# Reordering the first loads, and merging small copies and matmul pairs in windowed attention, in an eight-core transformer layer

### Which function is being tuned?

```python
xn = _layernorm(x, axis=-1)
x = x + attn_block(xn) + moe(xn)

def attn_block(x):                    # residual inside
    xi = rmsnorm(x @ down_w + down_b, norm1_w)          # 1024 -> 512
    x1, x2 = xi[..., :256], xi[..., 256:]
    o1 = _branch(x1, 10, 5, ...)      # window, shift; 8 heads of 32
    o2 = _branch(x2, 20, 10, ...)
    x = x + concat([o1, o2]) @ up_w + up_b
    h = rmsnorm(x, norm2_w)
    return x + gelu(h @ ffn_w1 + ffn_b1) @ ffn_w2 + ffn_b2

def moe(t):                           # 8 experts, computed densely
    logits = silu(t @ rw1 + rb1) @ rw2 + rb2
    w = softmax over the two largest logits, 0 elsewhere
    return t + sum_e w[:, e] * (silu(t @ ew1[e] + eb1[e]) @ ew2[e] + eb2[e])
```

### Which lines change?

Three parts. The loads of the first four tiles of x are issued ahead of those of the constants, and the `QBS` scalings are recorded after them. In s5 one copy of a strided PSUM view takes the place of two copies. In s6 the two accumulating matmuls of a pair are recorded as one operation. In the norm of the down projection two local functions are unfolded into the loop, with the same operations in the same order.

```diff
-    for n in CS:
-        P.op("sync", (lambda d=CS[n], a=CN[n].ap(): y_.dma_start(d[:, :], a)),
-             wr=[rCS[n]], dma="dc_" + n)
+    def emit_const_loads():
+        for n in CS:
+            P.op("sync", (lambda d=CS[n], a=CN[n].ap(): y_.dma_start(d[:, :], a)),
+                 wr=[rCS[n]], dma="dc_" + n)
...
-    P.op("scalar", (lambda: s_.mul(QBS[:, 0:2], CS["qb1"][:, 0:2], QSCALE)),
-         rd=[rCS["qb1"]], wr=[rQBS])
-    P.op("scalar", (lambda: s_.mul(QBS[:, 2:4], CS["qb2"][:, 0:2], QSCALE)),
-         rd=[rCS["qb2"]], wr=[rQBS])
...
         for tc in range(4):
             p0s[tc][0]()
+        emit_const_loads()
+        P.op("scalar", (lambda: s_.mul(QBS[:, 0:2], CS["qb1"][:, 0:2], QSCALE)),
+             rd=[rCS["qb1"]], wr=[rQBS])
+        P.op("scalar", (lambda: s_.mul(QBS[:, 2:4], CS["qb2"][:, 0:2], QSCALE)),
+             rd=[rCS["qb2"]], wr=[rQBS])
...
-                def xi_sq(nt):
+                for nt in range(NNT):
...
-                for nt in range(NNT):
-                    xi_sq(nt)
-                    xi_norm(nt)
...
-                        for b2 in range(2):
-                            P.op("scalar", (lambda b2=b2: s_.copy(
-                                AVS[:, 240 * p2 + nj * b2: 240 * p2 + nj * b2 + nj],
-                                PE2[:, 128 * b2: 128 * b2 + nj])),
-                                rd=[rPEa], wr=[rAVS[p2]])
+                        P.op("scalar", (lambda: s_.copy(
+                            AVS[:, 240 * p2: 240 * p2 + 2 * nj], PE2s[:, 0:2, 0:nj])),
+                            rd=[rPEa], wr=[rAVS[p2]])
...
-                            for kc in range(2):
-                                P.op("tensor", (lambda kc=kc, mc=mc, pcol=pcol:
-                                     t_.matmul(
-                                         PE2[0:128, pcol: pcol + nj],
-                                         WPJ[:, 256 * kc + 128 * mc:
-                                             256 * kc + 128 * mc + 128],
-                                         AVS[:, 240 * p2 + nj * kc:
-                                             240 * p2 + nj * kc + nj],
-                                         start=(kc == 0), stop=(kc == 1))),
-                                    rd=[rWPJ, rAVS[p2]], wr=[rpe])
+                            blds = [
+                                (lambda kc=kc, mc=mc, pcol=pcol: t_.matmul(
+                                    PE2[0:128, pcol: pcol + nj],
+                                    WPJ[:, 256 * kc + 128 * mc:
+                                        256 * kc + 128 * mc + 128],
+                                    AVS[:, 240 * p2 + nj * kc: 240 * p2 + nj * kc + nj],
+                                    start=(kc == 0), stop=(kc == 1)))
+                                for kc in range(2)]
+                            P.op("tensor", blds, rd=[rWPJ, rAVS[p2]], wr=[rpe])
```

More of the change, by code:

```diff
@@ L266, in build_nc @@
     blk = blk_cm.__enter__()
-    XLD_EARLY = 4
-    _early_xld = []
-    for n in CS:
-        P.op("sync", (lambda d=CS[n], a=CN[n].ap(): y_.dma_start(d[:, :], a)),
-             wr=[rCS[n]], dma="dc_" + n)
+    def emit_const_loads():
+        for n in CS:
+            P.op("sync", (lambda d=CS[n], a=CN[n].ap(): y_.dma_start(d[:, :], a)),
+                 wr=[rCS[n]], dma="dc_" + n)
     for n in BRANCH_CONSTS:
@@ L582, in xi_sq @@
                             rd=[rSQ, rCS["onesb"]], wr=[rPS])
-                    P.op("scalar", (lambda nt=nt: s_.activation(
-                        RSTD[0:1, 0:512], PS[0:1, 0:512], AF.Ln,
+                    P.op("scalar", (lambda: s_.activation(
+                        RSTD[0:1, :], PS[0:1, 0:512], AF.Ln,
                         bias=CS["epsc"][0:1, 1:2], scale=1.0 / 512)),
@@ L587, in xi_sq @@
                     P.op("scalar", (lambda: s_.activation(
-                        RSTD[0:1, 0:512], RSTD[0:1, 0:512], AF.Exp, scale=-0.5)),
+                        RSTD[0:1, :], RSTD[0:1, :], AF.Exp, scale=-0.5)),
                         rd=[rRSTD], wr=[rRSTD])
@@ L593, in xi_sq @@
                         rd=[rRSTD, rCS["onesf"]], wr=[rPC])
-                def xi_norm(nt):
                     for c in range(4):
```

### What does the profiler show before the change?

How to read it: one execution, slowest core, us unless ns; L and a number is a source line. 1 busy time by engine, 2 the same in 40 slices (tenths; PEclk the granted TensorE clock), 3 DMA queues, 4 the chain that set the end, 5 groups by cost and what they waited for, 6 DMA issues and landing times.

```text
span 2969.6 us, 30448 instructions; the slowest of 8 cores (2956.1 to 2969.6 us)
## 1 busy us (share of the span) xinstructions
PE 2567.4 (86%) x11344; PEld 1120.4 (38%) x11344; DVE 559.0 (19%) x699; ACT 633.0 (21%) x1002; POOL 61.6 (2%) x80
## 2 busy tenths in 40 slices
PE   3665565666798896999999999999999999999999
PEld 1221332332243342444444444444444444444443
DVE  6012761762303210100100100100100110110001
ACT  2232233231120111121121122122122112112222
POOL 0000000000000001000000000000000000000000
PEclk9986555556698798999999999999999999999999
DMA  5220000002400009006005105204204303303011
GB/s 131 29 45 0 1 1 1 1 1 39 75 1 0 1 0 156 15 1 98 16 1 89 26 1 80 34 1 72 43 1 65 49 1 57 57 0 57 29 43 43
DMA packets 65621, 100.92 MB, mean 34 GB/s; under 512 B 4819, under 2 KB 40148, under 8 KB 65484
## 3 DMA queue, kind: packets, MB, share of 16 engines
q0 software_dynamic: 58080, 80.78, 17.8%
q1 hardware_dynamic: 7404, 18.20, 1.9%
HBM read 171.36 MB, written 8.39 MB: 61 GB/s over the span
## 4 chain that ended last, share of the span: by engine, by line
PE 84%; issue 7%; DVE 4%; DMA 2%; ACT 2%; SPq 0%; another core or an unknown queue 0%; POOL 0%; DVEq 0%; ACTq 0%; POOLq 0%
PE PF L1113 31%; PE PF L1094 29%; PE PF L1002 4%; PE PF L977 4%; PE PBF L673 3%; PE PF L688 3%; PE PF L381 2%; DMA WE<-e2w 1%; PE PBF L919 1%; PE PF L706 1%; PE PF L630 1%; PE PF L556 1%; PE PBF L342 1%; DVE H L966 1%; PE PF L897 1%
## 5 line engine op out<-in xcount | busy, mean ns | idle before, releaser
L1113 PE MATMUL PF<-WE,EHS 128*128 128x512 bf16 x4096 | 918.7, 380 | 29.6 <-DMA WE<-e2w 10.6
L1094 PE MATMUL PF<-XN,WE 128*128 128x512 bf16 x4096 | 891.1, 379 | 14.0 <-DMA WE<-e1w 13.3
L1101 ACT ACTIVATE EHS<-PF,c_eb1c 128x512 bf16<-128x512 f32 x512 | 351.9, 687 | 1348.8 <-PE PF L1094 1348.6
L1113 PEld LDWEIGHTS PF<-WE,EHS 128*128 128x128 bf16 x4096 | 390.5, 98 | 545.3 <-issue 101.1
L1094 PEld LDWEIGHTS PF<-XN,WE 128*128 128x128 bf16 x4096 | 401.0, 98 | 498.5 <-issue 18.4
L1131 DVE SCALAR_TENSOR_TENSOR S<-PF,WTM,S 128x1024 bf16<-128x1024 f32 x128 | 164.3, 1284 | 1687.3 <-PE PF L1113 1468.3
L673 PE MATMUL PBF<-c_idb,E 120*120 120x120 bf16 (+1 forms) x288 | 91.4, 317 | 52.8 <-DVE E L667 15.2
L977 PE MATMUL PF<-H,WF 128*128 128x512 bf16 x512 | 121.6, 403 | 6.7 <-ACT MID L984 6.7
L1002 PE MATMUL PF<-WF,MID 128*128 128x512 bf16 x512 | 116.0, 379 | 3.9 <-ACT MID L984 3.9
L688 PE MATMUL PF<-PTS,VT 120*32 120x120 bf16 x272 | 70.9, 261 | 35.7
L673 PEld LDWEIGHTS PBF<-c_idb,E 120*120 120x120 bf16 (+1 forms) x288 | 48.3, 168 | 93.4 <-issue 90.8
(11 more groups left out here) (129 smaller groups left out, 989.4 us busy)
## 6 DMA issues: line engine op xcount, KB each, us to landing
WE<-e1w POOLq DMA_DIRECT2D x32, 1024.0 KB, 37.8
WE<-e2w POOLq DMA_DIRECT2D x32, 1024.0 KB, 19.1
XST<-x SPq DMA_DIRECT2D x16, 512.0 KB, 3.5
out<-OST SPq DMA_DIRECT2D x16, 512.0 KB, 2.6
WF<-f1w POOLq DMA_DIRECT2D x1, 4096.0 KB, 30.2
WF<-f2w POOLq DMA_DIRECT2D x1, 4096.0 KB, 54.1
WR<-r1w POOLq DMA_DIRECT2D x1, 2048.0 KB, 16.6
WDOWN<-dw POOLq DMA_DIRECT2D x1, 1024.0 KB, 12.6
```

Of the source, the lines that this page charges most:

```text
L1094: (lambda m=m, nt=nt, k=k, ps=ps, slot=slot: t_.matmul(ps[:, 0:512], WE13[slot][:, k, 128 * m: 128 * m + 128], XN3[:, k, 512 * nt: 512 * n ...
L1101: P.op("scalar", (lambda e=e, m=m, ps=ps: s_.activation(EHS3[:, m, 0:512], ps[:, 0:512], AF.Silu, bias=CS["eb1c"][:, 16 * e + m: 16 * e + ...
L1113: lambda k=k, h2=h2, tcl=tcl, e=e, PEx=PEx: t_.matmul(PEx[0:128, 512 * h2: 512 * h2 + 512], EHS3[:, k, 128 * tcl: 128 * tcl + 128], WE23[: ...
```

### How long did it take before?

| | before |
|---|---|
| device time, median of 3 | 2969.2 us (2967.12 to 2969.53) |
| profiled execution, its own time | 2971.09 us |
| span of its slowest core (core 2) | 2969.6 us |
| mean granted TensorE clock, core 2 | 0.893 |
| TensorE matmul busy | 2567.4 us (86%), 11344 instructions |
| VectorE busy | 559.0 us (19%) |
| ScalarE busy | 633.0 us (21%), 1002 instructions |
| chain that ended last: PE | 84% |

### What happened to the run time?

The edit saved 0.94% of the run time.

The changed kernel takes 2942.8 us (median of 10 runs, lowest 2940.3) against 2969.7 us (median of 10, lowest 2967.1): a ratio of 0.9906, 95% interval 0.9895 to 0.9917, or 26.9 us less. The forecast was 2942 us.

What follows compares the result with a forecast made beforehand. The prediction took TensorE to set the pace of attention, and TensorE or VectorE to set both changed stages. It summed 24 us from attention and 3 us from the start to 27 us less, 2942 us, range 2930 to 2957.

Steps and rivals of the forecast that it cites:

- TensorE sets the pace: Attention: VectorE idles 3.81 us a tile for L630 and ScalarE 2.10 us for L688, so TensorE bounds the stage.
- The merged copy: Attention, s5: one ScalarE copy of 240 columns takes 0.35 us in place of 0.60, 0.25 us less a tile.
- The grouping: Attention, s6: grouping removes two TensorE self-waits, pitch 0.15 instead of 0.41 us, about 0.25 us each, 0.5 a tile.
- The allowance for pipeline fill: Attention: a little taken off the per-tile gains for pipeline fill, leaving 0.7 us over 34 full tiles, 24 us.
- The start: Kernel start: with x loaded first, VectorE's first normalisation starts near 22 us instead of 24.91, 3 us less.
- the small constants queueing behind 2 MB of x: Kernel start: constants of the QBS scalings, ahead of ScalarE's first Ln, land at perhaps 19 us instead of 14.75.
- The other side: Granted clock recovers later after attention, costing 30 us or more, constants landing past 22 us: 2976 us; chance of slower 0.02.

### Why was the prediction right, and where a term of it missed?

**The main cause.** TensorE sets the pace of attention, and in each of its 34 full tiles the change takes 0.87 us from one place in TensorE's work: between the products with V and the next tile's scores. There the kernel before made the second matmul of each of the two accumulating pairs of the projection wait for the semaphore of the first, and made all four wait for two ScalarE copies. With the pairs grouped alone, each recorded as one operation, the kernel took 19.1 us less, with the two copies merged alone 7.2 us less; together 26.3 us, against 27.3 us for the whole change. The attention stage shrank by 28.6 us in the median of the cores, from 440.55 to 411.95 us, and no other stage became shorter by more than the cores differ among themselves.

**That TensorE sets the pace: right.** VectorE's first operation of a tile waits for TensorE's score products before (3.81 us) and after (2.94 us), and one tile's turn is 0.87 us shorter. What was taken from TensorE there came through.

**The merged copy, forecast 0.25 us a tile, 8.5 us in all: right.** The copy of 240 columns takes 0.359 us where two of 120 took 0.60 with the gap between them, and TensorE's wait went from 0.95 to 0.70 us. With the merged copy alone the stage lost 8.1 us. The size could be read from the slope between two widths of the same kind of operation. 120 more columns cost 359 - 259 = 100 ns, 0.83 ns a column. The Trainium skill, "ScalarE: Activation LUTs", section "What ACT_TABLE_LOAD costs", gives 0.833 ns an element; the trace agrees.

**The grouping, forecast 0.5 us a tile, 17 us: right in mechanism, too small.** It gave 0.62 us in a tile's turn (from the first projection product to the next tile's first score product, 1.10 to 0.48 us) and 20.0 us of the stage when it was done alone. The estimate took its pitch without waits, 0.15 us, from the eight score products of 1.2 us, and rounded down. But those have one such wait among them, 0.29 us ahead of the fifth one's weight load, as their fifth product writes the PSUM bank of the first; four projection products and the step to the next tile take 0.48 us without a wait, 0.12 us each. The row of the wait itself had the answer: 0.31 us ahead of the second weight load, and there are two such waits a tile, 0.62 us. The allowance for pipeline fill was not needed either. That it is the wait was shown by recording the pairs of the changed kernel as separate operations again, with their increments but without the dependence: 2941.7 us, and an attention stage of 411.95 us, that of the whole change. The Trainium skill, "TensorE: Matmul & The Clock Gate", sections "Single matmul latency" and "Back-to-back issue gap", puts one matmul of N columns at the lower clock at (219 + N)/1.2 ns and back-to-back ones N/1.2 ns apart, which makes 283 and 100 ns at N = 120; by these figures waiting for a product to complete would thus cost an estimated 183 ns. The trace has 0.31 us, so here the wait for the semaphore costs more than that, and the measured number decides.

**The start, forecast 3 us: wrong, it gave nothing.** The forecast was that x, loaded first, lets the first normalisation start near 22 us instead of 24.9. With the order of the loads changed alone the kernel took 2969.9 us against 2970.7 (ratio 1.0000, 0.9988 to 1.0012), and the router began 0.25 us earlier in the median of the cores. The prediction named the small constants queueing behind 2 MB of x, with ScalarE's scalings ahead of the first Ln. That happens, but it left out a second load: x is through by about 12 us, and from 12 to 18 us of the changed kernel the DMA engines spend 93% of their time on the 1 MB of weights that GpSimd loads in its own queue; no run here moves that load, so what it adds to the constants' wait stays open. Two numbers were off. The constants landed at 20.3 us, not 19. And the base was read from the slowest core alone, where the first normalisation started at 24.9 us; over the eight cores it ranged from 21.2 to 24.9 with a median of 22.95 us, and the change only narrowed that to 22.1 to 23.6, median 22.55. What was left, 0.4 us, was gone by the time the router's weight load was issued (84.8 and 84.75 us), and the last of the cores began the router at 104.0 us before and at 104.3 us after. With the two scalings put behind the layernorm stage as well, the start did gain, 3.5 us of the whole; it stopped there because the 1 KB constant that the first Ln reads itself landed only at 17.9 us. So the early loads moved the wait from x to a constant.

**The two errors offset each other.** Forecast 24 us from attention and 3 from the start, 27 in all; measured 28.6 in the attention stage, none at the start, 27.3 in all. That the forecast of 2942 us came nearer to the measured 2942.8 than its terms did is luck.

**The other side.** The prediction's way to a slower kernel was a clock that recovers later. The granted clock was 0.50 to 0.55 in attention before and 0.50 to 0.52 after, and 0.98 and 1.00 in the stretch from 800 to 900 us. It didn't happen. Nor did the constants land past 22 us.

**What stays open.** In the median of the cores the up projection begins 28.4 us earlier, the experts 27.3 us, and the work ends 28.8 us earlier (27.6 us on the slowest core). From the up projection to the experts a core takes 396 to 405 us with or without the change, so differences of 1 us between these figures aren't explained by any run here.

**What the change leaves.** The two waits taken out are not the only ones of their kind. In the kernel before, each of the eight products with V is an operation of its own on one PSUM bank, and so is each of the eight transposes ahead of them; seven of each still have their weight load 0.30 to 0.31 us late, and so has the fifth score product, 0.29 us. Fifteen such waits are an estimated 4.5 us of a turn that takes 9.05 us after the change. VectorE's own work in a turn, six operations of 1.16, 1.14, 1.16, 1.15, 0.20 and 1.16 us, 6.0 us in all, would set the pace before all of that came through. No run here takes these waits out.

### What carries over to other kernels?

Look for an engine that waits on its own semaphore: where a dependency helper makes each instruction an operation, accumulating matmuls into one bank wait for each other, and the row that hints at it is a short, constant idle time with no other engine as releaser ("issue") ahead of the later weight loads; the helper's code then tells whether it is such a wait. Count those waits, multiply by the idle time of the row itself, and accept the gain only where the next engine's rows show it waiting for this one. When loads are reordered, ask for each early consumer when its last and smallest input lands, and read the base from all cores, since the slowest core's start may just be the late end of a spread. And ask what other queues move at that time: the small constants here also shared the DMA engines with a load of GpSimd's queue.

### What did the runs show of the hardware?

- A TensorE matmul that waits for the one before it through a semaphore has its weight load 0.31 us late, at a granted clock of 0.50 to 0.55; with the two waits of a tile gone its turn was 0.62 us shorter. Two more semaphore increments, which nobody waits for, cost nothing that shows: 0.49 us for four products and the step to the next tile with four increments, 0.48 with two.
- A load of 1 KB took 2.9 us from issue to landing as the third of its queue, and 13.6 us behind four 512 KB loads, with a 1 MB load of another queue going on beside it both times. Having no large load of its own queue ahead was not enough: two 2 KB constants issued later, but still ahead of x, took 8.1 us.
